# Adding the residual on VectorE after the down projection, instead of through TensorE's accumulation

### What does this kernel compute?

```python
def _L0_ffn_ref(x, w_gate, w_up, w_down):   # H, I = 128, 352
    gate = fp4_linear(x, w_gate)
    y = fp4_linear(x, w_up)
    h = jax.nn.silu(gate) * y
    return fp4_linear(h, w_down)            # quantises h and w_down in blocks of 16
...
x = L0_attn_x                               # 8 x 512 x 128, float32
x = x + 0.5 * _L0_ffn_ref(_layernorm(x), w_gate, w_up, w_down)
x = x + _L0_attn_ref(_layernorm(x), W_q, W_k, W_v)
x = x + 0.5 * _L0_ffn_ref(_layernorm(x), w_gate, w_up, w_down)
```

### Which lines change?

The identity product falls out of each section of `b_d`, and the first product with `wdT` starts the section. `ffn_finish` moves from ScalarE to VectorE, where it adds the bank to the rows in `resid`. In VectorE's queue it stands in the last third of the step, after the second subtraction of the rows' rounding (`x_take_square`) and ahead of that of the hidden rows (`h_take_magic` of the second pair).

```diff
             # ScalarE
-            def ffn_finish(n, b):
-                act.wait_ge(s_down, 4 * n + 4)
-                s.activation(tiles(b), b_d[:, :].rearrange("p (t d) -> p t d", t=T), ACT.Copy).then_inc(s_ffn, 1)
...
-                        if pair(2 * k - 3):
-                            ffn_finish(g - 2, b - 2)
...
             # VectorE
+            def ffn_finish(n, b):
+                dve.wait_ge(s_down, 4 * n + 4)
+                v.tensor_tensor(tiles(b), b_d[:, :].rearrange("p (t d) -> p t d", t=T), tiles(b),
+                                ALU.add).then_inc(s_ffn, 1)
...
                         if x1:
                             x_take_square(g + 1)
+                        if pair(2 * k - 3):
+                            ffn_finish(g - 2, b - 2)
                         if pair(2 * k - 1):
                             h_take_magic(2 * g - 1, 1, start and k == 1)
...
             # TensorE
-            def down(n, j, g, b):
+            def down(n, j, g):
...
                     at = b_d[:, i * P:(i + 1) * P]
-                    t_.matmul(at, ident[:, :], resid[:, bass.ds(b * T + i, 1), :], start=True, stop=False)
                     pe.wait_ge(s_hqT, 2 * n + t + 1)
                     for c in range(FC):
                         r = P if c < FC - 1 else FLAST
                         last = t_.matmul(at, hqT[0:r, t, c * P:(c + 1) * P], wdT[0:r, c, :],
-                                         start=False, stop=(c == FC - 1))
+                                         start=(c == 0), stop=(c == FC - 1))
                     last.then_inc(s_down, 1)
```

More of the change, by code:

```diff
@@ L1116, in step @@
                         if pair(2 * k - 3):
-                            down(2 * g - 3, 1, g - 2, b - 2)
+                            down(2 * g - 3, 1, g - 2)
                         if seq(k):
@@ L1125, in step @@
                         if pair(2 * k - 2):
-                            down(2 * g - 2, 0, g - 1, b - 1)
+                            down(2 * g - 2, 0, g - 1)
                 return step
```

### What does the profiler show before the change?

The page is one execution under the profiler, slowest core; times in us unless marked ns, Lnnn a source line. Parts: engine busy times, 40 slices in busy tenths (PEclk is TensorE's granted clock), DMA queues, the critical chain, the costliest instruction groups (busy, mean ns, idle before and its releaser), DMA issues. The chain is left out here.

```text
span 288.1 us, 5651 instructions
## 1 busy us (share of the span) xinstructions
PE 245.2 (85%) x1487; PEld 189.1 (66%) x1487; DVE 221.4 (77%) x549; ACT 181.9 (63%) x417; POOL 212.9 (74%) x283
## 2 busy tenths in 40 slices
PE   0038899999999899999999996976799999999995
PEld 0024557777767769877877784753477678778784
DVE  2986989999999966446655657659999999989670
ACT  2546576777786565756655556385667867775562
POOL 5778598977979786646555597698979779787561
PEclk9999999999999999999999998899999999999999
DMA  6800000000000000000000000000001011011012
GB/s 161 233 0 1 1 1 2 0 1 0 0 0 2 1 0 2 0 2 2 0 3 0 0 0 0 3 0 0 0 3 39 0 36 36 0 39 36 2 45 66
DMA packets 7388, 5.19 MB, mean 18 GB/s; under 512 B 262, under 2 KB 6598, under 8 KB 7366
## 3 DMA queue, kind: packets, MB, share of 16 engines
q1 hardware_dynamic: 7366, 4.93, 6.2%
HBM read 2.83 MB, written 2.10 MB: 17 GB/s over the span
## 5 line engine op out<-in xcount | busy, mean ns | idle before, releaser
L1097 PE MATMUL b_d<-wdT,hqT 128*128 128x128 f32 (+1 forms) x384 | 54.0, 276 | 0.3 <-ACT hqT L644 0.2
L1060 PE MATMUL b_g<-wguT,xqT 128*128 128x352 f32 x128 | 47.6, 495 | 6.5 <-ACT hqT L644 3.7
L492 POOL TENSOR_TENSOR hq<-h_ngrid,h_nscale 128x352 f32<-128x352 f32 x64 | 49.9, 800 | 4.0 <-DVE h_ngrid L893 3.7
L481 POOL TENSOR_TENSOR h_v<-hid,h_inv 128x704 f32<-128x704 f32 x32 | 44.4, 1387 | 10.1 <-DVE h_inv L864 9.4
L1097 PEld LDWEIGHTS b_d<-wdT,hqT 128*128 128x128 f32 (+1 forms) x384 | 47.9, 191 | 1.2 <-ACT hqT L644 1.0
L1068 PE MATMUL b_u<-wguT,xqT 128*128 128x352 f32 x128 | 45.2, 477 | 2.1 <-DVE hid L842 2.1
L1060 PEld LDWEIGHTS b_g<-wguT,xqT 128*128 128x128 f32 x128 | 22.8, 198 | 19.6 <-ACT hqT L644 6.5
L644 ACT ACTIVATE hqT<-b_g 128x384 f32<-128x384 f32 x64 | 28.0, 488 | 11.7 <-PE b_g L1081 11.7
L1068 PEld LDWEIGHTS b_u<-wguT,xqT 128*128 128x128 f32 x128 | 24.1, 198 | 15.4 <-DVE hid L842 3.6
L954 DVE COPY probsT<-b_u 128x128 f32<-128x128 f32 (+3 forms) x32 | 15.6, 488 | 24.0 <-PE b_u L1144 24.0
L842 DVE TENSOR_TENSOR hid<-sg,b_u 128x704 f32<-128x704 f32 x32 | 27.3, 854 | 7.7 <-PE b_u L1068 7.7
(11 more groups left out here) (105 smaller groups left out, 489.8 us busy)
## 6 DMA issues: line engine op xcount, KB each, us to landing
out<-resid SPq DMA_DIRECT2D x8, 256.0 KB, 2.3
resid<-L_attn_x SPq DMA_DIRECT2D x2, 256.0 KB, 4.2
w_gate_raw<-L_ffn_w_gate SPq DMA_DIRECT2D x1, 176.0 KB
w_up_raw<-L_ffn_w_up SPq DMA_DIRECT2D x1, 176.0 KB
w_down_raw<-L_ffn_w_down SPq DMA_DIRECT2D x1, 176.0 KB, 5.5
qkv_raw<-L_attn_W_q SPq DMA_DIRECT2D x1, 64.0 KB, 8.3
qkv_raw<-L_attn_W_k SPq DMA_DIRECT2D x1, 64.0 KB, 3.3
qkv_raw<-L_attn_W_v SPq DMA_DIRECT2D x1, 64.0 KB, 3.7
```

Source lines behind the costliest of these rows:

```text
L481: g.tensor_tensor(h_v4[:, j, :].rearrange("p (n k) -> p n k", k=BLOCK), hid[:, j, :, :].rearrange("p t (n k) -> p (t n) k", k=BLOCK), h_in ...
L492: g.tensor_tensor(hq[:, j, t, 0:F].rearrange("p (n k) -> p n k", k=BLOCK), h_ngrid[:, j, t * F:(t + 1) * F].rearrange("p (n k) -> p n k", ...
L1060: last = t_.matmul(b_g[:, t, 0:F], xqT[:, par, c * P:(c + 1) * P], wguT[:, 0, :], start=True, stop=True)
L1097: last = t_.matmul(at, hqT[0:r, t, c * P:(c + 1) * P], wdT[0:r, c, :], start=False, stop=(c == FC - 1))
```

### What were the times without the change?

| quantity | value |
| --- | --- |
| median of 3 runs | 289.08 us |
| profiled execution, time | 289.92 us |
| its span, first to last instruction | 288.1 us |
| TensorE matmul busy | 245.2 us (85%) |
| VectorE busy | 221.4 us (77%) |
| GpSimd busy | 212.9 us (74%) |
| ScalarE busy | 181.9 us (63%) |
| mean granted TensorE clock | 0.993 of full |

### Faster or slower?

Slower: a run takes 1.2% more time than it did.

| quantity | before | after |
| --- | --- | --- |
| median time | 289.1 us (288.81 to 289.54) | 292.72 us (292.46 to 293.04) |
| ratio | | 1.0124, 95% interval 1.0106 to 1.0143 |
| the same pair on another chip | 288.71 us | 291.23 us, ratio 1.0085, interval 1.0057 to 1.0112 |
| profiled execution, span | 288.1 us | 290.7 us |
| TensorE matmul busy | 245.2 us | 236.5 us |

The kernel became slower, by 2.5 us on one chip and 3.6 us on the other; 295.6 us had been forecast.

What follows compares the result with a forecast made beforehand. The prediction took VectorE to set the steady pace, with TensorE close behind. It added 6.5 us for the new VectorE operation to 289.08 us, with the pass ends nearly cancelling, giving 295.6 us, range 292.8 to 298.2 us.

Steps and rivals of the forecast that it cites:

- the direction: Whole kernel: slower by over 0.2%, given a chance of 0.92.
- the added operation: VectorE's new 128x512 f32 operation: 0.60 to 0.70 us a step, 10 x 0.65 = 6.5 us over both passes.
- the freed TensorE time: Each step: 8 identity products off TensorE, one copy off ScalarE; claimed to buy nothing in the steady steps.
- Neither engine ends a wait of VectorE in the steady steps, so this buys nothing there: Steady steps of both feed-forward passes: VectorE sets the pace, so time freed on TensorE and ScalarE gains nothing.
- strongest counter-case: Steady steps: TensorE really sets the pace, freed 0.6 to 0.8 us a step outweighs the addition; near 286 us, faster 0.05.
- The ends of the passes: Last steps of both passes: 1 to 2 us gained from dropped identity products, set against VectorE's stall, nearly nothing left.
- The forecast stall: End of a pass: VectorE's addition waits for the down projection ahead of the h_ngrid subtraction, up to 1.3 us, partly hidden.

### Why was the prediction wrong: the direction and the added operation held, the freed TensorE time did not?

**The main cause.** One addition of 128x512 elements on VectorE costs 0.60 us of its queue in every step, and taking the identity products off TensorE gives back less than that. With the products alone taken out (the residual left out, nothing added to VectorE) the kernel took 283.47 us against 288.52 us before on one chip, 5.1 us less. With the whole change it took 291.23 us against 288.71 us on another, 2.5 us more. What separates the two is the addition on VectorE, with ScalarE's copy as the only other difference in each step: 242.30 - 233.94 = 8.4 us in the profiles, from the 5th of 32 starts of the hidden product `hid` to the end. The clock did not fall between the passes in either; in the profile with the addition one idle stretch of TensorE was filled with eight products of a zero matrix. The same span cut at the 14th, 20th and 30th start gives four stretches: the steady steps of the first pass, the end of that pass with the attention and the start of the second, the steady steps of the second, and its end.

**The added operation: right.** The prediction took it as 0.60 to 0.70 us in ten steps of full VectorE load, 6.5 us. Its start to the next start is 0.60 us, and ten such steps make 6.0 us. From the run with the products alone taken out to the kernel after, the two steady stretches grew by 51.22 - 48.22 = 3.00 us and 56.64 - 53.67 = 2.97 us, five times 0.60 each. The Trainium skill, in "Perfetto Trace Analysis", section "Optimizing Scalar/DVE Operations", says that where VectorE is saturated it may make sense to move work from it to ScalarE. This change moved work the other way, and the trace agrees with the rule: ScalarE had 2.8 us of each 11 us free in the steady steps, VectorE 0.5.

**"Neither engine ends a wait of VectorE in the steady steps, so this buys nothing there", of TensorE, ScalarE and the time freed on them: this step failed.** VectorE's queue did have one gap, 0.40 us before the sum over b_x, and the prediction took it as fixed; the row named VectorE's own statistics as its releaser. The sum also reads b_x, which ScalarE had written only at 69.06 us, after silu, after waiting 0.36 us for the gate product. VectorE's own work is 10.79 us, as the run with only the products taken out shows. What made the step 11.16 us long was a chain that went through TensorE with two of the four sections and their identity products (0.45 us), and on through ScalarE back to VectorE. TensorE's own work was only 10.54 us a step, for it waited 0.33 us for ScalarE and 0.29 us for GpSimd. The chain is read from the waits of one trace; that the products were in it is shown by the runs, the rest of its path was not tested. Hence the paces:

| kernel | VectorE's work | TensorE's products | steady step |
| --- | --- | --- | --- |
| before | without the addition | with | 11.16 us |
| products out, nothing added | without | without | 10.79 us |
| after | with the addition | without | 11.40 us |
| after, with a product of a zero matrix in the place of each identity product | with | with | 11.39 us |

A step lasts as long as the longer of VectorE's own work and that chain. VectorE's work had room to grow from 10.79 to 11.16 us before it showed: 10.79 + 0.60 = 11.39 us. So a steady step grew by 0.24 us and not by 0.65. Only where the first pass runs out, with VectorE full already before the change, did the addition cost 0.53 and 0.59 us. Together the steady stretches grew by 1.81 + 1.07 = 2.9 us and not by 6.5. The last row shows more: once the addition is there, taking the products off is worth nothing in these steps. The prediction had named TensorE as the real pace-setter in its strongest counter-case, as a way to a kernel of 286 us; what went through TensorE did set the pace, but by 0.37 us only, less than the 0.60 us of the addition.

**The ends of the passes, set to nearly nothing: right in sum, too small in both parts.** The prediction set 1 to 2 us of gain from the products against a stall of up to 1.3 us. Taking out the products alone gave 1.36 + 1.21 = 2.6 us in the second and the fourth stretch (the second also holds the attention, and 0.92 us of it came behind the last `hid` of the first pass); the addition took back 109.84 - 108.39 = 1.45 us and 24.60 - 23.66 = 0.94 us, 2.4 us in all. The forecast stall is there: VectorE waits 0.81 us for the down products, twice, with the subtraction into h_ngrid behind it. With the addition moved to the very end of the step these two waits are gone, and the kernel takes 0.7 us less. That the two parts cancel within 0.2 us was not worked out in the forecast, and is in part luck.

**What the prediction had not seen: the granted clock.** Where the attention starts, TensorE's idle time before the first product with the normalised rows grew from 1.22 to 2.27 us. Six of the ten runs of the kernel after had a mean clock of 0.985 to 0.988. Two of the six were profiled, and in both the clock stood at the lower level, 1.2 GHz, for about 3 us behind that idle time; this cost 1.7 us in each. On one chip the runs with the low mean clock took 292.75 and 293.38 us, where the others took 290.92 to 291.28 us. The fall is thus the likely reason for the distance between the two medians of this kernel, 291.23 and 292.72 us, though in four of the six runs it was not located in a trace; the kernel before had a mean clock of 0.988 in two of seven runs on a third chip, too. With the idle stretch filled by eight zero products none of six runs had a low mean clock. The Trainium skill, in "TensorE: Matmul & The Clock Gate", section "What's actually happening", says that the clock follows how busy TensorE has been of late; the fall right behind the idle time agrees with it. The same section says that the number of products at the lower level at a kernel's start varies from run to run. Here the fall in mid-kernel varied too: a kernel that differs from it only in eight later products, with the same 2.27 us of idle time kept the full clock in its profile. Whether the idle stretch is the whole cause is supported and not settled; the kernel with the addition at the very end had 1.52 us of idle time there in its profile, and two of its six runs had a low mean clock too, not located in a trace.

**The sum.** Without the fall of the clock the change costs +1.81 + 0.09 + 1.07 - 0.27 = 2.7 us in the profiles, 2.5 us in the medians of one chip. The forecast of +6.5 us had the direction and the price of the operation, and left out what the lighter TensorE queue gives back in the steady steps, about 3.1 us (1.19 + 1.90). The first measurement, 292.72 us, lies only 0.08 us under the lowest forecast time of 292.8 us, and that nearness is luck: its four runs all had the low mean clock, which the forecast did not hold, and without the fall the kernel takes about 291.1 us.

### What carries over to other kernels?

When an engine is nearly full, take its own work in a step, that is the measured step less its waits, and add the new operation: here 11.16 - 0.40 + 0.60 = 11.36 us. The new step cannot be shorter than this, so the change costs at least this less the old step, 0.20 us here (0.24 us measured), and it costs the whole operation only where the engine had no wait before. The largest sum of an engine need not be the step: before the change neither TensorE (10.54 us) nor VectorE (10.79 us) needed the 11.16 us, which a chain through four engines took. A gap in a full engine's queue is worth following through every input of the operation behind it, for the named releaser can be one that had long been done. And put an operation that waits for another engine behind the ones that are ready.

### What did the runs show of the hardware that I had not expected?

Removing work from a nearly full TensorE made room for a fall of its clock: idle 2.27 us, then four passes of 352 columns in 2.56 us instead of 1.35 us, in some runs of one and the same kernel and not in others (1.7 us of 291). Below 30 us the profiled run of the kernel before had gate passes of 2.71 us for four with a granted clock of 1.00 in the records, while the first profile of the kernel after had 1.45 us for the same ones. It is not the change: the second profile of the unchanged kernel after had 2.71 us as well, also with 1.00 in the records, and began its steady steps 1.0 us later than the first. The granted clock in the records does not explain these passes.
